# Six chained blocks for 64 tokens: the way to the first attention's weights is rebuilt (loads, constant rows, sines, early keys, flag)

## The chip, the cores and the metric

The kernel runs on one core of one Trainium2 chip. The metric is the device time of one execution in microseconds; the time given for a kernel is the median of its runs. The profile is that of one execution.

## What is computed

64 tokens of width 128 pass six blocks, each added to the stream: a cross attention with a state-space part and an MLP, a gated linear block, a mixture of experts, a second cross attention, a self attention and a second mixture. The change lies in the first:

```python
scores = jnp.einsum('bthd,bghd->bhtg', Q, K) / np.sqrt(DH).astype(np.float32)   # 4 heads x 64 tokens x 6272 context rows
scores = jnp.where(vision_mask[:, None, None, :], scores, -jnp.inf)
topv, topi = jax.lax.top_k(scores, K_TOP)                                         # 32 of 6272
probs = jax.nn.softmax(topv, axis=-1)
attn_mean = attn.mean(axis=1)
c_t = jnp.einsum('btg,bgd->btd', attn_mean, V)
...
dtA = dt[:, None] * A                        # the state-space kernel K: 128 channels x 64 states
dC = C * (jnp.exp(dtA) - 1.0) / A
powers = jnp.exp(dtA[:, :, None] * jnp.arange(L))
K = 2.0 * jnp.einsum('dn,dnl->dl', dC, powers).real
```

`c_t` scales and shifts (FiLM) what goes into and comes out of the convolution with `K`.

## The kernel before

Every engine has its own program, written out by hand; engines meet at named semaphores, and the order within an engine is that of the code. TensorE's helper `one` stands on one line, so all its products have that line (L1047).

The 256 rows (4 heads by 64 tokens) of the scores are two halves of 128 partitions. `SB0` cuts the 6272 columns of a half into 13 banks of 512 (the last has 128). For bank n TensorE multiplies `qq` (queries already multiplied by the key weights) with `ctxT`, the context transposed: 96 rows, row 96 the mask as an addend, row 97 ones. ScalarE writes the mask row piece by piece (`mask_row`, L467) and copies each bank to `scores` (`evac_scores`, L472). VectorE takes the 8 largest of each 128 columns (`chunk_max`, L706) into `cand`, 392 candidates a row. `top32` (L715, L717) draws the 32 largest from them in four rounds, then counts how many candidates reach the 32nd and how many of these were eighth in their chunk (`cnt`, L721, L722, `bad`, L724). If a chunk could have hidden one of the 32, the flag is set and VectorE draws them anew from the whole rows (L759 to L762). The flag goes over TensorE (`rep_ready`, `flag_ps`), is read by VectorE, and `topk_final` follows.

Beside this runs the state-space kernel: angles (`turns`), whole turns taken off (`kint`, partly VectorE L731, L732), one Sin over 24 x 128 elements on ScalarE (L493), exponentials (`mags`), and a chain on GpSimd, which ends in `s4p` and `s4q` (L424, L425, `s4_pq`). TensorE multiplies those (`m1_ps`), VectorE masks the product (`m1`, L779). `project_keys` works at the keys of the later cross attention, bank by bank: one product, then twice what is left after a bf16 copy. Four banks are early, the others fill TensorE's waits in the following stages (`K_AT`).

Then comes the attention in 13 groups of 512 columns: ScalarE's Exp (L540), VectorE's masking and mixing (L789 twice, L792 once a group), TensorE's transposes (L1146) and products with `ctxn`, and the spectrum of the convolution in portions (`SPECTRUM_AT`). Then the FiLM product, and its VectorE result `xm`.

Of the kernel before, what the change touches and what calls it, by code (L numbers as in the profile page):

```python
# [14 lines left out]
U8 = mybir.dt.uint8  # L15
# [33 lines left out]
FILL = {"n3": 2, "acc": 2, "n4T": 1, "v2": 4, "s2": 5, "pT": 2, "o2": 1, "y2": 8, "u6T": 1, "h6T": 2}  # L49
# [16 lines left out]
BLOB_A = {"x": (T, D), "ident": (P, P), "wq0": (D, D), "wkT0": (D, KA), "mask_h0": (P, H0)}  # L66
BLOB_S = {"a_re": (P, D), "a_im": (P, D), "c_re": (P, D), "c_im": (P, D), "log_dt": (P, D),
          "turn0": (P, 1), "mask_h1": (P, H1)}
# [69 lines left out]
def perceiver_kernel(nc, dram, out):  # L138
    with ExitStack() as ctx:
# [8 lines left out]
        blob = {n: sb(n, [P, width(t)]) for n, t in BLOBS.items()}  # L148
# [29 lines left out]
        gmask = ctxn[DC:DC + 1, 0:G // 4].bitcast(U8)  # L178
# [54 lines left out]
        cand, cwork = carve(mid, P, (2, NC * 8), (2, NC * 8))  # L233
        s4p, s4q, g4, _, ge = carve(moe_w1, P, (D, RA), (D, RB), (16, D), (16,), (NC * 8,))
# [3 lines left out]
        turns, kint = carve(late, P, (24, D), (24, D))  # L238
        mags, smore = carve(probs, P, (16, D), (5, D))
# [1354 lines left out]
```

## Time and profile before

| | |
|---|---|
| time before, median of 3 runs | 289.56 us (287.56 to 292.24) |
| time of the profiled execution | 283.66 us |
| its span, first to last instruction | 281.9 us |
| TensorE busy | 233.9 us (83%) |
| VectorE busy | 179.7 us (64%) |
| ScalarE busy | 154.0 us (55%) |
| GpSimd busy | 55.0 us (20%) |
| mean granted TensorE clock | 0.939 |

The shares are means over stages that differ, so the stages have to be read one by one. The profiled execution's 283.66 us lies 1.76 us over its span and under all three runs timed.

### The profile page before, as it was taken

What the parts mean: (1) busy time and instruction counts of PE and PEld (TensorE: products, weight loads), DVE (VectorE), ACT (ScalarE), POOL (GpSimd) and SP (SyncE); (2) the same over time, 40 slices, a digit from 0 to 9 for tenths busy, and PEclk for the clock granted to TensorE, in tenths of its full rate; (3) what the DMA queues carried; (4) which work ended last, traced back from release to release, by engine and by line L of the source; (5) the groups of instructions that cost most, each with busy time, mean ns of one, the idle gap of its engine ahead of it and who ended that gap; (6) DMA issues with size and microseconds to landing.
All of it is one profiled execution on the core that took longest, in us unless ns stands there. A gap on an engine that the chain in (4) does not pass through costs nothing.

```text
span 281.9 us, 5267 instructions
## 1 busy us (share of the span) xinstructions
PE 233.9 (83%) x2071; PEld 142.5 (51%) x2071; DVE 179.7 (64%) x463; ACT 154.0 (55%) x251; POOL 55.0 (20%) x87
## 2 busy tenths in 40 slices
PE   1899398448699888878788999999999998977684
PEld 0334043347498443434558866666666666632223
DVE  2279999789996233436266587777877873054553
ACT  2596996488464178464337565566566656602021
POOL 3889489600400001000023000000000000000120
PEclk9999879757989999799999999999999999989979
DMA  6998400110006650000199899999989995600000
GB/s 186 260 363 192 201 2 0 39 40 0 0 0 227 228 217 2 0 0 1 29 99 131 103 131 114 119 116 115 115 98 109 118 112 188 263 0 2 0 0 5
DMA packets 5389, 27.67 MB, mean 98 GB/s; under 512 B 1995, under 2 KB 2188, under 8 KB 3735
## 3 DMA queue, kind: packets, MB, share of 16 engines
q1 hardware_dynamic: 5365, 27.34, 49.9%
q8 instruction: 16, 0.26, 0.4%
q14 instruction: 8, 0.07, 0.1%
HBM read 17.66 MB, written 0.03 MB: 63 GB/s over the span
## 4 chain that ended last, share of the span: by engine, by line
PE 38%; ACT 5%; DVE 5%; issue 2%; POOL 2%; DVEq 0%; POOLq 0%
PE B L1047 22%; PE A L1047 14%; ACT probs L626 3%; PE B L1367 1%; POOL rstd L359 1%; ACT moe_w L606 0%; POOL ctxn L442 0%; POOL ctxn L440 0%; POOL probs L437 0%; DVE late L1016 0%; PE B L1453 0%; DVE acc L899 0%; DVE probs L979 0%; DVE late L1008 0%; DVE probs L985 0%
## 5 line engine op out<-in xcount | busy, mean ns | idle before, releaser
L939 DVE TENSOR_REDUCE mx<-B 128x1 f32<-128x512 f32 (+1 forms) x104 | 65.0, 656 | 17.7 <-PE B L1047 17.1
L626 ACT ACTIVATE probs<-A 128x896 f32<-128x896 f32 x56 | 50.6, 917 | 26.5 <-PE A L1047 26.2
L359 POOL TENSOR_TENSOR rstd<-ve,mhalf 64x1 f32<-64x1 f32 x10 | 5.5, 550 | 197.1 <-DVE ve L662 171.0
L1047 PE MATMUL B<-probs,scores 128*32 128x128 f32 x736 | 34.0, 280 | 2.5 <-ACT probs L626 2.5
L1047 PE MATMUL A<-ctxT,qq 98*128 98x512 f32 (+1 forms) x52 | 27.5, 689 | 5.6 <-ACT scores L472 4.8
L1047 PE MATMUL B<-scores,moe_w 128*128 128x512 bf16 (+2 forms) x104 | 24.1, 340 | 0.1
L1047 PEld LDWEIGHTS B<-probs,scores 128*32 128x32 f32 x736 | 19.0, 109 | 10.0 <-ACT probs L626 5.8
L1047 PEld LDWEIGHTS A<-ctxT,qq 98*128 98x128 f32 x52 | 11.3, 228 | 22.5 <-issue 10.7
L706 DVE MAX8 mid<-scores 128x8 f32<-128x128 f32 x98 | 19.3, 275 | 4.9 <-ACT scores L472 4.8
L1047 PE MATMUL A<-moe_w 112*128 112x128 bf16 (+2 forms) x146 | 20.2, 284 | 0.0
L789 DVE SCALAR_TENSOR_TENSOR probs<-scores,top,probs 128x512 f32<-128x512 f32 (+1 forms) x26 | 17.6, 720 | 0.0
L1047 PEld LDWEIGHTS A<-moe_w 112*128 112x128 bf16 (+2 forms) x146 | 15.3, 140 | 3.9 <-issue 0.4
L540 ACT ACTIVATE probs<-scores,negm 128x512 f32<-128x512 f32 (+1 forms) x26 | 16.3, 686 | 0.0
L1047 PE MATMUL A<-moe_w,ctxT 112*128 112x128 bf16 x196 | 15.5, 219 | 0.0
L1047 PEld LDWEIGHTS A<-moe_w,ctxT 112*128 112x128 bf16 x196 | 12.5, 97 | 5.4 <-issue 1.6
L472 ACT ACTIVATE scores<-A 128x512 f32<-128x512 f32 (+1 forms) x26 | 13.8, 570 | 2.3 <-PE A L1047 2.1
L1047 PE MATMUL A<-blob_l,ctxT 128*128 128x136 f32 x98 | 13.5, 282 | 0.7 <-ACT scores L553 0.7
L1047 PEld LDWEIGHTS A<-blob_l,ctxT 128*128 128x128 f32 x98 | 12.9, 190 | 2.1 <-ACT scores L553 1.1
L1047 PE MATMUL B<-mid,ctxn 128*96 128x128 f32 x98 | 13.3, 284 | 0.0
L1047 PEld LDWEIGHTS B<-mid,ctxn 128*96 128x96 f32 x98 | 12.2, 173 | 0.0
L1047 PE MATMUL B<-k_early,moe_w 128*128 128x512 bf16 x32 | 10.8, 382 | 0.9 <-DVE moe_w L945 0.6
L502 ACT ACTIVATE scores<-A 128x512 bf16<-128x512 f32 (+1 forms) x9 | 5.1, 566 | 11.7 <-PE A L1047 11.7
(367 smaller groups left out, 379.2 us busy)
## 6 DMA issues: line engine op xcount, KB each, us to landing
ctxT<-scores SPq DMA_DIRECT2D x20, 132.0 KB, 4.7
ctxn<-in_ctxn SPq DMA_DIRECT2D x1, 2352.0 KB, 15.1
moe_w<-in_moe_w SPq DMA_DIRECT2D x1, 2304.0 KB, 9.4
ctxn<-in_moe_w SPq DMA_DIRECT2D x1, 2304.0 KB, 8.5
scores<-in_e_gu SPq DMA_DIRECT2D x1, 2048.0 KB, 7.7
ctxT<-in_ctxT SPq DMA_DIRECT2D x3, 588.0 KB
ctxT<-k_early SPq DMA_DIRECT2D x24, 64.0 KB, 4.4
blob_m<-in_blob_m SPq DMA_DIRECT2D x1, 1467.0 KB, 14.3
```

The costliest lines, as they stand in the source:

```text
L359: nc.gpsimd.tensor_tensor(rstd[:, :], ve[:, :], mhalf[0:T, :], ALU.pow).then_inc(S["rstd_ready"], 1)
L472: A_(scores[:, k * G + s:k * G + s + w], A[:, n % 4, 0:w], ACT.Copy).then_inc(S["scores_evac"], 1)
L502: A_(key_tile(0, n), key_bank(n), ACT.Copy).then_inc(S["k_hi"], 1)
L540: A_(probs[:, (b % RING) * 1024 + k * BANK:(b % RING) * 1024 + k * BANK + w], scores[:, k * G + b * BANK:k * G + b * BANK + w], ACT.Exp, b ...
L626: A_(probs[:, (n % RING) * 1024:(n % RING) * 1024 + w], A[:, 2 * (n % 2):2 * (n % 2) + 2, :].rearrange("p a b -> p (a b)")[:, 0:w], ACT.Ex ...
L706: last = V.max(cand[:, k, 8 * c:8 * c + 8], scores[:, k * G + c * P:k * G + (c + 1) * P])
L789: last = V.scalar_tensor_tensor(e[k], scores[:, k * G + b * BANK:k * G + b * BANK + w], top[:, k, TOPK - 1:TOPK], e[k], ALU.is_ge, ALU.mult)
L939: V.tensor_reduce(mx[:, m, t:t + 1], bank[:, 0:SB0[t][1]], AX_X, ALU.max).then_inc(S["max_used"], 1)
L1047: return mm(out_, lhsT, rhs, start=start, stop=stop)
L1367: last = mm(o1_ps[:, 2 * m + h, :], accs[:, m % 2, h * T:(h + 1) * T], W["sel_o"][:, at + 9 * h:at + 9 * h + 9], start=False, stop=True, s ...
```

## The change

- **Loads.** All on SyncE's queue, in another order: a small blob `blob_x` (the tokens, an identity of 64), the mask, `blob_s`, `blob_a`, then `ctxT` in cuts of 2, 3, 4 and 4 banks with `blob_c`, `rows` and `tmask` between the second and the third, then `blob_m`, `blob_l` and, without a wait, `ctxn`. `ctxT` has 96 rows instead of 98. The load `pad` (735 KB) is gone.
- **Rows from 96 up set on chip.** VectorE, GpSimd and ScalarE each fill a third of rows 96 to 127 of `ctxT` with ones; ScalarE turns the mask (now 32 x 196) into addends with one instruction and sends them to row 96 by a DMA from its own queue. The product that added the mask's row to `qq` (`e_mask`) is gone, and so are the four `mask_row` instructions.
- **Clock fillers.** TensorE multiplies ones 9 times before the first transpose, and once after it and each of the two products of the queries.
- **Chunks of 196** instead of 128 columns: 32 chunks, 256 candidates a row.
- **Sines** in four pieces (1024 elements; an absolute value, 1152 and 1152 elements), spread behind banks 10 to 16; cosines from the absolute value. 17 angles instead of 24. The exponentials stand ahead of the first bank. GpSimd's chain is shortened, part of it before the sines are there.
- **Keys:** three banks early instead of four; the third's last step behind the flag, the fourth bank joins the stage after the FiLM product.
- **Flag.** TensorE sums the counts themselves, so `bad` and the copy `rz` go. ScalarE computes the Exp of the first group before the flag is known; the softmax sums and the masking of `m1` move behind the first group's L789.

```diff
-SPECTRUM_AT = {0: (0, 4), 3: (4, 6), 4: (6, 8), 5: (8, 10), 6: (10, 12), 7: (12, 14), 8: (14, 16)}
-K_EARLY = 4
-K_AT = {"early": (0, 6), "film": (4, 5), "xf": (5, 6), "y": (6, 8), "up": (8, 9), "mlp": (9, 11), "gla": (11, 12), "moe": (12, 14),
+SPECTRUM_AT = {2: (0, 4), 3: (4, 6), 4: (6, 8), 5: (8, 10), 6: (10, 12), 7: (12, 14), 8: (14, 16)}
+K_EARLY = 3
+K_AT = {"early": (0, 4), "flag": (4, 5), "film": (3, 5), "xf": (5, 6), "y": (6, 8), "up": (8, 9), "mlp": (9, 11), "gla": (11, 12), "moe": (12, 14),
...
-SIN_AT, TURNS_AT = 14, 3
+ROUND_AT, INV_AT = 2, 4
+SIN_AT = {10: "q", 12: "abs", 14: "sin", 16: "cos"}
...
+            act.wait_ge(S["const_ready"], 1)
+            n = ones_cuts[3] - ones_cuts[2]
+            A_(ctxT[DC:P, ones_cuts[2]:], onec[DC:P, 0:1].to_broadcast([P - DC, n]), ACT.Copy).then_inc(S["mask_row"], 1)
+            act.wait_ge(S["ld_gmask"], 16)
+            A_(mask_f, gmask, ACT.Copy, scale=-NEG, bias=NEG).then_inc(S["mask_row"], 1)
+            act.wait_ge(S["mask_row"], 4)
+            act.dma_start(ctxT[DC:KM, :], mask_f).then_inc(S["ld_mask"], 16)
...
-            link(tt(kint[:, 0:8, :], turns[:, 0:8, :], al, ALU.mult))
-            link(tt(kint[:, 8:16, :], turns[:, 8:16, :], be, ALU.mult))
-            link(tt(kint[:, 16:24, :], kint[:, 0:8, :], kint[:, 8:16, :], ALU.add))
-            tt(s4p[:, :, :].rearrange("p d l -> p l d"), kint[:, 16:24, :], mags[:, 0:8, :], ALU.mult).then_inc(S["s4_pq"], 1)
-            tt(s4q[:, :, :].rearrange("p d l -> p l d"), turns[:, 16:24, :], mags[:, 8:16, :], ALU.mult).then_inc(S["s4_pq"], 1)
+            tt(cosb[:, 0:8, :], cosb[:, 0:8, :], al, ALU.mult)
+            link(tt(kint[:, 0:8, :], kint[:, 0:8, :], be, ALU.mult))
+            link(tt(cosb[:, 0:8, :], cosb[:, 0:8, :], kint[:, 0:8, :], ALU.add))
+            tt(s4p[:, :, :].rearrange("p d l -> p l d"), cosb[:, 0:8, :], mags[:, 0:8, :], ALU.mult).then_inc(S["s4_pq"], 1)
...
+            V.memset(quarter[:, :], float(np.pi / 2.0))
             V.memset(onec[:, :], 1.0).then_inc(S["const_ready"], 1)
+            V.memset(ctxT[DC:P, ones_cuts[0]:ones_cuts[1]], 1.0).then_inc(S["mask_row"], 1)
+            V.memset(qq0[DC:KM, :], 1.0)
...
-            dve.wait_ge(S["scores_evac"], 2 * len(SB0))
-            V.tensor_scalar_add(rz0[:, :], bad[:, :], 0.0).then_inc(S["rep_ready"], 1)
             dve.wait_ge(S["flag_ps"], 1)
-            link(V.tensor_reduce(flagf[:, 0:1], B[1][0:1, 0:2], AX_X, ALU.add))
+            link(V.tensor_reduce(flagf[:, 0:1], B[1][0:1, 0:4], AX_X, ALU.add))
```

VectorE in the first half of the scores, before: chunk maxima (MAX into `mid`, 8 a row), the work on the angles (`late`), the first steps of `top32`.

```order
L706 MAX mid<-scores 128x8 x12
L731 TENSOR_SCALAR late<-late 128x2048
L732 TENSOR_TENSOR late<-late 128x2048
L734 RECIPROCAL moe_w<-moe_w 128x128
L706 MAX mid<-scores 128x8 x37
L715 MAX top<-mid 128x8
L717 MATCH_REPLACE mid<-top,mid 128x392
```

The same place after the change:

```order
L710 TENSOR_SCALAR late<-late 128x1152
L720 MAX mid<-scores 128x8 x5
L710 TENSOR_SCALAR late<-late 128x1024
L720 MAX mid<-scores 128x8 x5
L751 RECIPROCAL moe_w<-moe_w 128x128
L753 TENSOR_SCALAR neg_id<-blob_c 128x128
L720 MAX mid<-scores 128x8 x22
L736 MATCH_REPLACE mid<-top,mid 128x256
```

49 maxima of 128 columns become 32 of 196, the subtraction over 2048 elements has gone to GpSimd, and `neg_id` has come in from the start of the program.

VectorE from the last count to the flag, before (`cnt` holds the counts, `bad` and `rz` what TensorE sums, `flagf` that sum):

```order
L722 TENSOR_REDUCE cnt<-moe_w 128x1
L724 TENSOR_TENSOR bad<-cnt 128x1
L740 TENSOR_SCALAR rz<-bad 128x2
L742 TENSOR_REDUCE flagf<-B 1x1
L743 TENSOR_SCALAR flag<-flagf 1x1
```

And after:

```order
L741 TENSOR_REDUCE cnt<-B 128x1
L742 TENSOR_REDUCE cnt<-B 128x1
L759 TENSOR_REDUCE flagf<-B 1x1
L760 TENSOR_SCALAR flag<-flagf 1x1
```

The two instructions between the count and the sum are gone.

TensorE from the FiLM product (`late,cT`) to the transform of its result (`xm,blob_m`), before; `ctxT,blob_l` is the first product of a bank of keys, `scores,neg_id` takes off a bf16 copy:

```order
L1047 MATMUL B<-late,cT 64x512
L1047 MATMUL A<-ctxT,blob_l 128x512
L1047 MATMUL B<-xm,blob_m 65x128 x2
L1087 MATMUL A<-scores,neg_id 128x512
L1047 MATMUL B<-mid,blob_m 64x128 x4
```

And after:

```order
L1067 MATMUL B<-late,cT 64x512
L1067 MATMUL A<-ctxT,blob_l 128x512 x2
L1108 MATMUL A<-scores,neg_id 128x512
L1067 MATMUL B<-xm,blob_m 65x128 x2
L1108 MATMUL A<-scores,neg_id 128x512 x2
L1067 MATMUL B<-mid,blob_m 64x128 x4
```

A second first product and one step that waits for ScalarE's copy now stand between the FiLM product and the transform, and one step more between the transform and the inverse.

## Rows read from the trace of the kernel before

**Rows 1.** Stretches: us, busy us of each engine (instructions), PEclk, DMA share, GB/s.

```profile
61.80:93.60 31.80, 28.00 (x183) 23.99 (x183) 26.65 (x44) 18.26 (x33) 3.00 (x5) 0.87 0.19 72
```

**Rows 2.** Timeline, 0 to 22 us: start us, us, engine, line, what [idle before <-releaser].

```profile
0.85 0.27 DVE L682 MEMSET onec<- 128x256 f32 x1 [0.85 <-PEq L1586]
...
3.38 0.29 DVE L660 BATCH_NORM_STATS2 st<-blob_a 64x6 f32<-64x128 f32 x1 [1.78 <-DMA blob_a<-in_blob_a]
...
5.16 0.22 DVE L689 TENSOR_SCALAR nt<-x 64x128 f32<-64x128 f32 x1
...
8.48 1.17 PE L1047 MATMUL B<-onec,rows 1*98 1x256 f32 x2
...
8.83 1.48 ACT L467 ACTIVATE ctxT<-ctxn 1x1536 f32<-1x1536 uint8 x1 [3.67 <-DMA ctxT<-in_ctxT]
...
10.45 8.70 PE L1047 MATMUL A<-ctxT,qq 98*128 98x512 f32 x14 [0.80 <-ACT ctxT L467]
```

**Rows 3.** Stretches again, the first and some later banks of the scores.

```profile
10.40:13.00 2.60, 2.55 (x3) 1.17 (x4) 0.00 (x0) 1.77 (x2) 2.19 (x8) 1.00 1.03 260
...
22.00:25.00 3.00, 3.00 (x10) 1.42 (x9) 3.00 (x17) 2.04 (x5) 3.00 (x1) 1.00 0.96 152
```

**Rows 4.** Timeline, VectorE's rows of the first half and its top 32.

```profile
17.53 1.21 DVE L731 TENSOR_SCALAR late<-late 128x2048 f32<-128x2048 f32 x1
...
18.77 2.29 DVE L732 TENSOR_TENSOR late<-late 128x2048 f32<-128x2048 f32 x1
...
20.98 0.95 DVE L734 RECIPROCAL moe_w<-moe_w 128x128 f32<-128x128 f32 x1
...
21.84 7.19 DVE L706 MAX8 mid<-scores 128x8 f32<-128x128 f32 x37
...
29.07 0.57 DVE L715 MAX8 top<-mid 128x8 f32<-128x392 f32 x1
...
35.19 9.57 DVE L706 MAX8 mid<-scores 128x8 f32<-128x128 f32 x49
```

**Rows 5.** Timeline, the state-space work on GpSimd and ScalarE.

```profile
8.13 0.30 POOL L378 TENSOR_SCALAR late<-scores 128x128 f32<-128x128 f32 x1
...
16.86 0.37 POOL L380 TENSOR_SCALAR late<-scores,blob_s 128x128 f32<-128x128 f32 x1
...
25.75 1.28 ACT L493 ACT_TABLE_LOAD   x1
...
28.81 2.76 ACT L493 ACTIVATE late<-late 128x3072 f32<-128x3072 f32 x1 [1.77 <-POOL late L390]
...
51.96 2.37 POOL L425 TENSOR_TENSOR moe_w<-late,probs 128x1024 f32<-128x1024 f32 x1
```

**Rows 6.** Timeline, VectorE from the last count to the second attention group.

```profile
50.68 1.34 DVE L724 TENSOR_TENSOR bad<-cnt 128x1 f32<-128x1 f32 x1
...
52.05 2.31 DVE L740 TENSOR_SCALAR rz<-bad 128x2 f32<-128x2 f32 x1
...
56.14 0.17 DVE L763 TENSOR_SCALAR negm<-top 128x2 f32<-128x2 f32 x1 [1.18 <-issue]
...
58.46 1.28 DVE L779 TENSOR_TENSOR moe_w<-A,blob_s 128x512 f32<-128x512 f32 x2
...
61.77 1.41 DVE L789 SCALAR_TENSOR_TENSOR probs<-scores,top,probs 128x512 f32<-128x512 f32 x2
```

**Rows 7.** Timeline, after the FiLM product.

```profile
96.36 1.12 PE L1047 MATMUL A<-ctxT,blob_l 128*128 128x512 f32 x2
...
97.42 0.65 PE L1047 MATMUL B<-xm,blob_m 64*65 64x128 f32 x4
97.52 0.60 ACT L502 ACTIVATE scores<-A 128x512 bf16<-128x512 f32 x1 [5.34 <-PE A L1047]
```

**Rows 8.** DMA issues: what, queue, count, KB each, median us from issue to landing.

```profile
ctxT<-k_early SPq DMA_DIRECT2D x24, 64.0 KB, 4.4
...
tmask<-in_tmask SPq DMA_DIRECT2D x1, 0.1 KB, 12.3
```

More of the change, by code:

```diff
@@ L24 @@
 NC = G // P
+KM = DC + 1
 KA = DC + 2
+CH = 196
+NCH = G // CH
 H0, DH0 = 4, 32
@@ L374, in _ @@
+            for l in range(8):
+                last = ts(turns[:, l, :], sth[:, :], float(RB * l) / (2.0 * np.pi), 0.0, ALU.mult, ALU.add)
+            last.then_inc(S["s4_turns"], 1)
+            for l in range(8):
+                last = ts(turns[:, 9 + l, :], sth[:, :], float(l) / (2.0 * np.pi), W["turn0"], ALU.mult, ALU.add)
+            last.then_inc(S["s4_turns"], 1)
+            tt(g4[:, 0, :], W["a_re"], W["a_re"], ALU.mult)
             link(tt(g4[:, 1, :], W["a_im"], W["a_im"], ALU.mult))
@@ L375, in _ @@
             tt(g4[:, 2, :], g4[:, 0, :], g4[:, 1, :], ALU.add).then_inc(S["s4_inv"], 1)
-            for l in range(8):
-                nc.gpsimd.tensor_scalar(turns[:, l, :], stt_[:, :], float(RB * l), 0.25, ALU.mult, ALU.add)
-                nc.gpsimd.tensor_scalar(turns[:, 8 + l, :], stt_[:, :], float(RB * l), 0.0, ALU.mult, ALU.add)
-                last = nc.gpsimd.tensor_scalar(turns[:, 16 + l, :], stt_[:, :], float(l), W["turn0"], ALU.mult, ALU.add)
-            last.then_inc(S["s4_turns"], 1)
@@ L522, in _ @@
             keys_at("early")
-            for k in range(2):
-                act.wait_ge(S["negm0"], k + 1)
-                A_(ztop[:, k, :], top[:, k, :], ACT.Exp, bias=negm0[:, k:k + 1], accum_out=z0[:, k:k + 1])\
-                    .then_inc(S["z0_ready"], 1)
-            act.wait_ge(S["s4_pq"], 2)
-            act.wait_ge(S["topk_final"], 1)
+            act.wait_ge(S["top1_ready"], 2)
+            link(A_(negm0[:, :], top[:, :, 0], ACT.Copy, scale=-1.0))
             def evac_attn(b):
@@ L535, in _ @@
             for b, cs in enumerate(GROUPS):
+                if b == 1:
+                    keys_at("flag")
+                    act.wait_ge(S["topk_final"], 1)
+                    for k in range(2):
+                        A_(ztop[:, k, :], top[:, k, :], ACT.Exp, bias=negm0[:, k:k + 1], accum_out=z0[:, k:k + 1])\
+                            .then_inc(S["z0_ready"], 1)
+                if b == 2:
+                    act.wait_ge(S["s4_pq"], 2)
                 for k in range(2):
@@ L703, in chunk_max @@
                 dve.wait_ge(S["scores_evac"], n + 1)
-                for i in range(w // P):
-                    c = s // P + i
-                    last = V.max(cand[:, k, 8 * c:8 * c + 8], scores[:, k * G + c * P:k * G + (c + 1) * P])
+                for c in range(NCH):
+                    if s < CH * (c + 1) <= s + w:
+                        last = V.max(cand[:, k, 8 * c:8 * c + 8], scores[:, k * G + c * CH:k * G + (c + 1) * CH])
                 last.then_inc(S["scores_max"], 1)
@@ L1097, in project_keys @@
                         key_minus(i - 1, 0, "k_hi", "k_rest")
-            pe.wait_ge(S["ld_l"], 32)
+            pe.wait_ge(S["ld_l"], 16)
             pe.wait_ge(S["const_ready"], 2)
             project_keys("early")
-            pe.wait_ge(S["rep_ready"], 1)
-            one(B[1][0:1, 0:2], onec[:, 0:1], bad[:, :]).then_inc(S["flag_ps"], 1)
+            pe.wait_ge(S["rep_ready"], 2)
+            one(B[1][0:1, 0:4], onec[:, 0:1], cnt[:, :]).then_inc(S["flag_ps"], 1)
+            project_keys("flag")
+            pe.wait_ge(S["ld_m"], 16)
+            one(A[0:DC, 2, :], W["wvT0"], W["film_w"]).then_inc(S["wcf_ps"], 1)
             pe.wait_ge(S["s4_pq"], 2)
```

305 lines of the change are left out of this document (154 added, 151 removed).

## The prediction

> **What bounds the kernel now.** I read the timeline up to 100 us first, because everything that the diff touches lies there, then the busy time of each engine by stretches. Three things are to be seen. In the attention proper, from 61.8 to 93.6 us, VectorE is busy 26.65 of 31.80 us [rows 1]; its groups follow one another every 2.1 us, so an earlier first group moves all that follows. Up to there VectorE carries the chain too: it takes maxima without a pause from 21.84 to 29.03 us (37 in 7.19 us), draws the top 32 until 35.2, takes 49 maxima in 9.57 us, and draws again [rows 4]. And at the end of that chain two tiny instructions take 1.34 and 2.31 us; both end when a multiplication of GpSimd ends, the second at 54.36 beside the last one, which runs from 51.96 to 54.33 [rows 5, 6]. The first half starts at 10.45 us [rows 2]. The mark I work towards is the first L789 of the second group, at 61.77 us [rows 6], because on both sides of the change the masking of `m1` is done ahead of it.
>
> **The start of the scores.** The layer norm began at 3.38 us, when its load was there [rows 2]. VectorE now first fills a third of the rows: 2176 columns. A fill of 256 columns took 0.27 us [rows 2], so 2.3 us by the mean and less if part of the 0.27 is fixed; I take 2.2, with 0.3 for the filling of one row of `qq`. The norm then begins near 4.2, 0.8 later. Against that: the copy `nt` between the norm and the transpose goes (0.3 from start to start), and the product with the mask's row (1.1) [rows 2]. The clock: the granted clock reads 1.00 (2.4 GHz) in both stretches, yet 3 of the first products of the scores fill 2.55 us, 0.85 each, and ten later fill 3.00, 0.3 to 0.43 each [rows 3]; twice the time is what the lower level, 1.2 GHz, would give. Nothing ran on TensorE ahead of them but a few small products. With twelve fillers I take the query's products at half their time, 1.0 us off the chain, and the scores at full pace from the first bank. The wait for `mask_row` (0.2) goes as well. Sum: 10.45 + 0.8 - 0.3 - 1.1 - 1.0 - 0.2 = 8.65 us.
>
> Two things can be later. GpSimd's fill has no row: if a column costs what VectorE's does it ends at 2.9, at twice that at 5. ScalarE's fill of 2048 columns costs 2.0 by the 1.48 us for 1536 [rows 2]; behind a table load (1.28) it ends at 4.1, the mask at 4.5. So the mask's DMA leaves between 4.6 and 5.2. How long it takes beside the queue of SyncE no row shows. Nearest are copies from one place on chip to another, 64 KB in 4.4 us on a filled queue, and the 128 bytes of `tmask`, 12.3 us behind the context [rows 8]. It holds 25 KB and has a queue to itself, so I take a little under the former, 3.5 us, which just fits 8.65; the latter is a rival below. The context is no limit: before, the first 1.2 MB were there at 8.83 [rows 2], and now 0.76 MB precede the first two banks.
>
> **First half.** GpSimd set 24 angles in 9.1 us, from 8.13 to 17.2, 0.38 each [rows 5]. Nine now come first, near 9.9, the other eight at 13. VectorE takes whole turns off 1152 and 1024 elements: at 1.21 us for 2048 that is 0.7 and 0.6; the 2.29 us subtraction is GpSimd's. A maximum of 128 columns costs 0.195 us (9.57/49), one of 392 costs 0.57 [rows 4]; for 196 that gives 0.26 to 0.29, and I take 0.27, 8.7 us a half instead of 9.57. So VectorE: 0.7 to 10.7, five maxima to 12.0, a wait for the angles, 0.6 to 13.6, five maxima to 15.0, the reciprocal (0.95) to 15.9. Then `neg_id`, a copy of the kind of the `rz` that waited for GpSimd [rows 6]. GpSimd is then in a subtraction of 1152 elements (2.7 us by 2.37 for 1024 [rows 5]), from 14.5 to 17.2, so VectorE resumes at 17.4. 22 maxima more end at 23.4.
>
> The Trainium skill ("SBUF — State Buffer", Who interferes with whom) says that a copy or `tensor_scalar` in a two-port mode and a GpSimd instruction exclude each other for the whole instruction. By that rule, the trace agrees: L740 waits out L425. Were it false, `neg_id` would cost 0.2 us and the first half end at 23.2, at the limit that comes next.
>
> That limit is the sine. ScalarE's banks up to the eleventh are done at 19.3; then a table load (1.28) and 1024 elements (1.0 by 2.76 for 3072) [rows 5] end at 21.7, and banks 11 and 12 are there at 22.6, their maxima at 23.2. TensorE is faster: 12.25 banks at 0.85 us from 8.65 end at 19.1, near 20.4 with a wait for the third cut. I take 23.4 for 29.07, **5.7 us** off.
>
> **Top 32, second half, flag.** Seven steps of `top32` over 256 instead of 392 columns: by 0.57 - 0.195 over 264 columns, at most 0.19 each, by proportion 0.2; I take 0.15, with the comparison and the count 1.35, and 0.25 for `bad` and `negm`: 6.1 becomes 4.5, **1.6** off. The second half's maxima run without a wait (ScalarE holds three sine pieces and ten banks by 33.5, ahead of VectorE's need from 27.9 on): 9.6 becomes 8.7, **0.9** off. From its end to what TensorE sums took 9.6 us, 44.76 to 54.36 [rows 4, 6]; now 4.5, since the counts go straight there and the two blocked instructions are gone: **5.1** off. `rep_ready` comes at 23.4 + 4.5 + 8.7 + 4.5 = 41.1 us. The flag's round trip stays 1.95 us (54.36 to 56.31 [rows 6]): `topk_final` at 43.05.
>
> From there to the mark it was 5.46 us (56.31 to 61.77). Now: L789 twice 1.4, the sums 1.1, L792 0.75, `m1` 1.28 (all as before), 4.55 us, since the Exp of the first group no longer comes after: **0.9** off. The mark falls at 47.6 instead of 61.77, together **14.1 us** earlier.
>
> **GpSimd's chain beside it.** The sines end at 28.5. Nine small steps follow (4.2) and four large ones at 2.4 (2.37 and the step to the next [rows 5]): `s4_pq` at 42.3. TensorE's 16 instructions on it took 3.8 us, so `m1_ps` at 46.1; VectorE reaches `m1` at 46.3. The two tie. TensorE's other work ahead (three banks of keys, 33.5 to 40.5) is hidden by VectorE's 8.7 and 4.5; what is queued behind TensorE's wait for `s4_pq` is the first transpose, not due before 46.3. Each microsecond that GpSimd is later goes to the mark at once.
>
> **After the mark.** The attention keeps its pace and is priced at nothing: the four spectrum products moved to the third group (2.1 us) find TensorE idle before the sixth, where VectorE has its side work. SyncE's later loads hang on events that move along. After the FiLM product a second first product (1.1) and a step that waits for ScalarE's copy (0.6) stand ahead of the transform. That started at 97.42, right behind the one product [rows 7]; now 97.4 + 0.9 for the second, the copy of the first done at 98.1, the step to 98.6: **1.3** later, and 0.2 for one step more in the next stage. I take +1.5; between 0 (if later waits take it up) and 3.
>
> **Sum.** 14.1 - 1.5 = 12.6 us. On the profiled execution: 283.66 - 12.6 = 271.1 us, span 269.3. Against the median of the runs, 289.56, it gives **277 us**, 4.3% less. The profiled execution lay 5.9 under that median, and the three runs spread over 4.7 us; about 2% is what a measurement of this kernel can tell from no change.
>
> **Rivals.** (a) *The mask's transfer is late.* It goes from 32 rows to one, while 3 MB stand in SyncE's queue. If it were served only after the context, the scores would start at 17 instead of 8.65. All loads being there, VectorE would run 11.1 us from 18 and end the half near 29: 6 us of the gain are lost, 283 us. It is the case of `tmask` [rows 8]. For it speaks that the DMA engines are busy 1.03 of that stretch [rows 3]; against it the queue of its own. The Trainium skill ("DMA: Bandwidth & Descriptors", Queues, rings and completion order) has each DMA engine take turns between the queues by packets; by that rule the transfer waits for about one packet, and no row here shows it. (b) *GpSimd becomes the bound.* Its steps are chained and it shares something with VectorE. If the first angles come 2 us later and each long subtraction waits for VectorE, `s4_pq` is 3 us later: 280 us. (c) *The fast path gives way: slower.* With chunks of 196, one chunk that holds 8 of a row's 32 largest is enough to set the flag. Then VectorE draws 32 anew from 6272 columns: 16 passes over the whole row; at 0.57 for 392 columns 9 us each, 146 us, and the time is above 400 us. In the reference's own inputs the fullest chunk of 196 holds 7, so it decides at one more. In rows drawn evenly it would happen in 4 of 100 inputs, with 128 columns in 0.3. (d) *The gain is given back* in the attention, if TensorE, now with the spectrum bunched and a low clock, falls behind, and in the stages after: 4 us, 281 us. (e) *More comes:* the maxima at 0.26, the half not stopped by the sine, keys absorbed: 3 us, 274 us.
>
> **How the numbers follow.** Forecast, within 2.5 us of 277: 0.5; (e) 0.15; (b) and (d) 0.2; (a) 0.1; (c) 0.02; no effect for reasons not seen 0.03. The range 271.5 to 283.5 us leaves out (c), part of (a) and what lies under (e). Faster by over 2% needs less than 283.8 us: 0.93; the same 0.05; slower 0.02.
>
> **What would show it.** The first product of the scores at 8 to 9.5 us and 0.43 us an instruction from the start; the first step of `top32` at 23 to 24; no VectorE instruction on a small tile over 1 us near the flag; the sum on TensorE near 41; GpSimd's last large multiplication ending near 42; the second group's L789 near 47.6; the FiLM product 14 us earlier than 95.36 and the transform 3.3 instead of 2.1 us behind it. It would be wrong if the mask lands after 10 us, if the sine holds bank 11 beyond 23, or if GpSimd ends after 44.

## The result, and the profile after

| | before | after |
|---|---|---|
| median time, same chip | 289.0 us (284.4 to 292.4, 10 runs) | 278.49 us (276.39 to 281.08, 10 runs) |
| ratio | | 0.971 (95% interval 0.9644 to 0.9776) |
| profiled execution | 283.66 us | 278.85 us |
| its span, mean granted clock | 281.9 us, 0.939 | 277.0 us, 0.938 |

By the ratio the change makes the kernel 2.9% faster (2.2 to 3.6%); 4.3% and 277.0 us were forecast. The forecast saw a gain of 12.6 us against the profiled execution, and the profile shows 4.9. Of the missing 7.7 us, 5.1 lie in the part that was changed and 2.6 behind it. A ratio here compares fast runs with fast runs, so it need not be the quotient of the medians.

The page's shares of busy time say little, as before: TensorE 87 instead of 83%, GpSimd 17 instead of 20%.

```profile
PE 240.2 (87%) x2081; PEld 143.4 (52%) x2081; DVE 173.4 (63%) x424; ACT 152.3 (55%) x253; POOL 48.0 (17%) x73
```

What counts is the timeline. This is the start of the changed kernel (start us, us, engine, line, what, and in brackets the idle time before and what ended it), the counterpart of [rows 2]:

```profile
1.22 4.02 PE L1067 MATMUL A<-onec 128*128 128x512 bf16 x9 [1.22 <-DVE onec L689]
...
1.68 1.87 DVE L690 MEMSET ctxT<- 32x2176 f32 x1 [0.51 <-issue]
...
4.35 0.60 ACTq L470 DMA_DIRECT2D ctxT<-acc  x1
...
4.43 0.29 DVE L666 BATCH_NORM_STATS2 st<-blob_x 64x6 f32<-64x128 f32 x1
...
8.48 1.17 PE L1067 MATMUL B<-scores,blob_a 128*96 128x256 f32 x2
...
9.68 0.42 DVE L706 COPY qq<-B 96x256 f32<-96x256 f32 x1 [1.26 <-PE B L1067]
...
11.19 15.49 PE L1067 MATMUL A<-ctxT,qq 97*128 97x512 f32 x30 [1.12 <-issue]
```

The fill took 1.87 us and the norm began at 4.43, near the 4.2 foretold. But the queries' last product still took 1.17 us, with eleven of the twelve fillers ahead of it, and `qq` is ready at 10.10 us. Then TensorE waits 1.12 us more. The page shows "issue" there; the only thing that its next instruction waits for beside `qq` and the context is the mask's transfer. It was issued at 4.35 and landed 6.7 us later, at 11.05 (DMA issues; KB, us to landing):

```profile
ctxT<-acc ACTq DMA_DIRECT2D x1, 24.5 KB, 6.7
```

So the scores start at 11.19 instead of 8.65, and later than before (10.45). ScalarE's copies of the banks, VectorE's `neg_id` and the sine, the counterparts of [rows 3 to 5]:

```profile
13.27 0.60 ACT L483 ACTIVATE scores<-A 128x512 f32<-128x512 f32 x1 [3.40 <-PE A L1067]
...
14.97 0.60 ACT L483 ACTIVATE scores<-A 128x512 f32<-128x512 f32 x1 [1.11 <-PE A L1067]
...
16.68 0.60 ACT L483 ACTIVATE scores<-A 128x512 f32<-128x512 f32 x1 [1.11 <-PE A L1067]
...
17.91 0.60 ACT L483 ACTIVATE scores<-A 128x512 f32<-128x512 f32 x1 [0.63 <-PE A L1067]
...
19.76 2.36 POOL L396 TENSOR_TENSOR late<-late 128x1024 f32<-128x1024 f32 x1
...
20.20 2.00 DVE L753 TENSOR_SCALAR neg_id<-blob_c 128x128 bf16<-128x128 f32 x1
...
23.91 0.60 ACT L483 ACTIVATE scores<-A 128x512 f32<-128x512 f32 x1 [0.26 <-PE A L1067]
...
24.53 1.28 ACT L488 ACT_TABLE_LOAD   x1
...
25.82 1.06 ACT L488 ACTIVATE late<-late 128x1024 f32<-128x1024 f32 x1
...
26.79 0.75 ACT L483 ACTIVATE scores<-A 128x512 f32<-128x512 f32 x2
...
27.40 1.16 DVE L720 MAX8 mid<-scores 128x8 f32<-128x196 f32 x4 [0.44 <-ACT scores L483]
...
28.59 0.43 DVE L729 MAX8 top<-mid 128x8 f32<-128x256 f32 x1
```

Banks come 1.70 us apart until 16.68, then after 1.23, then 0.86 apart: TensorE works at half pace for three and a half banks (before it was at half pace in its first products too [rows 3]). Behind bank 10 (copied from 23.91) ScalarE loads the table and takes the first sine, then copies banks 11 and 12, whose maxima VectorE is waiting for. `top32` begins at 28.59; 23.4 was foretold, and before it was 29.07 [rows 4].

From there to the second group's L800, on VectorE, GpSimd and TensorE, against [rows 4 to 6]:

```profile
33.09 8.53 DVE L720 MAX8 mid<-scores 128x8 f32<-128x196 f32 x32
...
44.20 2.37 POOL L430 TENSOR_TENSOR moe_w<-late,probs 128x1024 f32<-128x1024 f32 x1
...
46.53 0.15 DVE L759 TENSOR_REDUCE flagf<-B 1x1 f32<-1x4 f32 x1 [0.28 <-PE B L1067]
...
46.82 1.91 PE L1067 MATMUL A<-blob_m 128*96 128x512 f32 x2
...
48.53 3.31 PE L1067 MATMUL A<-moe_w 128*128 128x128 f32 x16
...
51.88 1.29 DVE L810 TENSOR_TENSOR moe_w<-A,blob_c 128x512 f32<-128x512 f32 x2 [0.66 <-PE A L1067]
...
53.09 1.40 DVE L800 SCALAR_TENSOR_TENSOR probs<-scores,top,probs 128x512 f32<-128x512 f32 x2
```

No small VectorE instruction is long any more; the mark stands at 53.09 instead of 61.77, 8.7 us earlier (14.1 foretold). Then the FiLM product and the transform, against [rows 7]:

```profile
86.55 1.07 PE L1067 MATMUL B<-late,cT 96*64 96x512 f32 x2 [0.31 <-DVE cT L828]
...
89.68 0.65 PE L1067 MATMUL B<-xm,blob_m 64*65 64x128 f32 x4
...
95.16 0.34 DVE L673 TENSOR_SCALAR hn<-xt,mv,rstd 64x128 f32<-64x128 f32 x1 [0.67 <-POOL rstd L368]
```

The product is 8.8 us earlier than before, `hn` 7.5 (102.68 before): the key steps put in cost 1.3. The rest goes in stages that the change doesn't touch. Busy time by stretches (us, busy us of TensorE, its weight loads, VectorE, ScalarE, GpSimd, granted clock, DMA share, GB/s), the stretch from `vT` to the last expert's product, in the changed kernel:

```profile
113.40:126.90 13.50, 12.55 (x80) 5.95 (x79) 5.59 (x23) 6.78 (x13) 0.00 (x0) 0.87 0.00 0
```

The same work in the kernel before:

```profile
121.00:132.90 11.90, 10.95 (x80) 5.54 (x79) 5.58 (x23) 6.68 (x13) 0.00 (x0) 1.00 0.00 1
```

The same 80 instructions keep TensorE busy 12.55 us at a granted clock of 0.87 and 10.95 at 1.00, and the stretch is 1.6 us longer. With 0.9 more by 142.6 us the lead of 7.6 us at `vT` has shrunk to 5.1; it is 4.9 at the end.

### The profile page after: what moved, and what is told of

The parts are those of the page before. It is cut to its first block, busy times and chain, and to the rows that moved or that the text cites. A ratio compares the mean times of both kernels' runs of the same rounds, so it can differ in the third digit from the quotient of the medians.

```text
span 277.0 us, 5232 instructions
## 1 busy us (share of the span) xinstructions
PE 240.2 (87%) x2081; PEld 143.4 (52%) x2081; DVE 173.4 (63%) x424; ACT 152.3 (55%) x253; POOL 48.0 (17%) x73
## 4 chain that ended last, share of the span: by engine, by line
PE 39%; ACT 5%; DVE 5%; issue 2%; POOL 1%; DVEq 0%; POOLq 0%
PE B L1067 23%; PE A L1067 15%; ACT probs L632 3%; PE B L1391 1%; POOL rstd L368 1%; ACT moe_w L612 0%; POOL ctxn L447 0%; POOL ctxn L445 0%; DVE late L1036 0%; PE B L1477 0%; DVE acc L919 0%; DVE late L1028 0%; DVE probs L1005 0%; DVE mx L959 0%; DVE probs L999 0%
## 5 line engine op out<-in xcount | busy, mean ns | idle before, releaser
L1067 PE MATMUL B<-scores,moe_w 128*128 128x512 bf16 (+1 forms) x112 | 27.3, 344 | 0.5 <-DVE mx L959 0.4
L1067 PE MATMUL A<-ctxT,qq 97*128 97x512 f32 (+1 forms) x52 | 25.2, 640 | 2.0 <-issue 1.1
L720 DVE MAX8 mid<-scores 128x8 f32<-128x196 f32 x64 | 17.6, 346 | 5.5 <-ACT scores L483 5.5
L1067 PEld LDWEIGHTS A<-ctxT,qq 97*128 97x128 f32 x52 | 10.4, 211 | 17.6 <-issue 12.3
L800 DVE SCALAR_TENSOR_TENSOR probs<-scores,top,probs 128x512 f32<-128x512 f32 (+1 forms) x26 | 17.6, 720 | 0.1
L1067 PE MATMUL A<-onec 128*128 128x512 bf16 x40 | 14.8, 487 | 1.2 <-DVE onec L689 1.2
L1067 PEld LDWEIGHTS A<-blob_l,ctxT 128*128 128x128 f32 x98 | 13.6, 199 | 2.1 <-issue 1.2
L1067 PE MATMUL A<-blob_l,ctxT 128*128 128x136 f32 x98 | 14.1, 290 | 0.2 <-ACT scores L559 0.2
L1067 PE MATMUL A<-ctxT,blob_l 128*128 128x512 f32 (+1 forms) x22 | 12.1, 639 | 0.0
```

Source lines behind the costliest of these rows:

```text
L720: last = V.max(cand[:, k, 8 * c:8 * c + 8], scores[:, k * G + c * CH:k * G + (c + 1) * CH])
L800: last = V.scalar_tensor_tensor(e[k], scores[:, k * G + b * BANK:k * G + b * BANK + w], top[:, k, TOPK - 1:TOPK], e[k], ALU.is_ge, ALU.mult)
L1067: return mm(out_, lhsT, rhs, start=start, stop=stop)
```

## The experiments

Where no count is given, the time is one run; all edits are to the changed kernel, but for the first and the seventh. "Mark" is the first L800 (L789 before) of the second group. The ten times of the changed kernel reach from 276.4 to 281.1 us, so a single time doesn't tell such edits apart, and the profiles are read up to the mark.

**e1, the kernel before once more.** No edit.

> The kernel before, unchanged, profiled once more. Theory (the trace of before that was shown happened to be a lucky execution in its later stages): the mark, the first masking of the second attention group, stands again at 61.8 us, within 0.3, while the stretch from the first product of the mixture of experts to the end, 159.0 us in the first trace, is 1 to 4 us longer. Rival (the change itself costs the 3.8 us that the trace lost behind the mark): that stretch is again 159.0 within 0.5. The timed ratio is 1 within its interval.

Ratio 1.0024 (0.9971 to 1.0076); the profiled execution has a span of 285.3 us at a clock of 0.916. Its mark is at 61.91, 0.14 from the first one's, and `c2T`, just ahead of the FiLM product, at 93.74 against 93.61. All 3.4 us more lie behind: the way to the mark repeats closely, and what follows varies with the clock. The execution in the profile of before was a short one.

**e2, no mask transfer** (the mask isn't applied to the scores).

```diff
-            act.dma_start(ctxT[DC:KM, :], mask_f).then_inc(S["ld_mask"], 16)
...
-            pe.wait_ge(S["ld_mask"], 16)
+            pe.wait_ge(S["mask_row"], 4)
```

> Left out: the mask's transfer into row 96, so the mask isn't applied. Theory A (the scores wait for that transfer, which landed 6.7 us after its issue at 4.35): the first product of the scores starts at 10.1 to 10.3 instead of 11.19, right behind the copy of qq, and the mark of the second group moves from 53.09 by about 1 us to 52.0. Theory B (the wait of 1.1 us is for the first cut of the context): it stays at 11.2 and so does the mark.

280.96 us. The first product of the scores starts at 10.15, right behind `qq`, the mark at 52.32. The 1.1 us wait is the transfer's; of it 0.8 reach the mark. The first banks still come 1.7 us apart.

**e3, no fillers ahead of the scores.**

```diff
-FILL = {"x0": 9, "x0T": 1, "q0": 1, "qq0": 1, "n3": 2, ...
+FILL = {"n3": 2, ...
```

> The twelve clock fillers before the scores taken out. Theory A (they never raised the clock: nine of them took 0.45 us each and the first three banks still took 1.7 us each): the first banks keep 0.85 us an instruction, the first score product starts at 11.2 and the mark is at 53.1 within 0.4; perhaps the clock rises later by a bank, then up to 0.9 later. Theory B (they gave part of the clock): the banks at half pace become four or five, and the mark comes at 54 to 55.

282.34 us. The transfer landed only after 8.2 us this time, so the scores start at 12.62. The copies of the banks again come 1.7 us apart up to 18.11, and full pace is reached no later than in the changed kernel by much, near 18 instead of near 17.3 us (the next copy is at 18.98):

```profile
14.70 0.60 ACT L483 ACTIVATE scores<-A 128x512 f32<-128x512 f32 x1 [4.84 <-PE A L1067]
...
18.11 0.60 ACT L483 ACTIVATE scores<-A 128x512 f32<-128x512 f32 x1 [1.11 <-PE A L1067]
```

In these executions the twelve fillers of the change brought no pace to the scores.

**e4, more of them** (21 instead of 12).

```diff
-FILL = {"x0": 9, "x0T": 1, "q0": 1, "qq0": 1, "n3": 2, ...
+FILL = {"x0": 12, "x0T": 2, "q0": 2, "qq0": 5, "n3": 2, ...
```

> Fillers 12, 2, 2 and 5 instead of 9, 1, 1 and 1, so that TensorE has hardly a pause from 1.2 us to the scores. Theory A (the clock stayed at its lower level because of the pause of 1.3 us ahead of the first transpose and those after it): the scores run at 0.43 us an instruction from the first bank; the three slow banks (2.6 us) are won, and the sine's bank comes 2.6 us earlier unless GpSimd's angles are the later; the mark moves to 51 to 52. Theory B (TensorE is not what the first half waits for): the banks are fast but the mark stays at 53.1 within 0.4, because VectorE loses its time to neg_id and the wait for the angles. If the fillers hold up the query's chain, the first score product starts later than 11.2.

280.05 us, median of 4; ratio 0.9817 (0.9736 to 0.9899). The transfer took 7.5 us, the scores started at 11.93, yet every bank came at full pace:

```profile
13.06 0.60 ACT L483 ACTIVATE scores<-A 128x512 f32<-128x512 f32 x1 [3.20 <-PE A L1067]
...
13.92 0.60 ACT L483 ACTIVATE scores<-A 128x512 f32<-128x512 f32 x1 [0.26 <-PE A L1067]
...
50.07 1.41 DVE L800 SCALAR_TENSOR_TENSOR probs<-scores,top,probs 128x512 f32<-128x512 f32 x2
```

TensorE still idles 1.20 us ahead of the first transpose and 2.05 us, for the mask, ahead of the scores. The queries' last product now takes 0.67 us instead of 1.17 and is done at 8.80 instead of 9.65; full pace is worth 0.85 us there, but the scores wait for the mask all the same. Bank 10 is copied at 21.64 instead of 23.91, `top32` begins at 26.32, the wait ahead of `m1` is gone, and the mark is 3.0 us earlier. The profiled execution's span is 274.0. The four times don't set it apart from the changed kernel.

**e5, the longer fill, and the sines later** (behind banks 12, 13, 15 and 17).

```diff
-SIN_AT = {10: "q", 12: "abs", 14: "sin", 16: "cos"}
+SIN_AT = {12: "q", 13: "abs", 15: "sin", 17: "cos"}
```

> On the kernel with more fillers: the sine pieces stand behind banks 12, 13, 15 and 17 instead of 10, 12, 14 and 16. Theory A (in the first half VectorE waits for the banks behind the first sine piece): the first step of top32 starts near 25.2 instead of 26.3. Theory B, which goes with it (GpSimd's chain, which starts from the last sine, ties with VectorE at m1): the last large multiplication ends 0.5 to 1.5 us later than at 44.3, and the mark doesn't move to the front in spite of the earlier top 32: 49.8 to 51. Rival: GpSimd has slack, then the mark comes at 49.0.

280.38 us. `top32` begins at 25.84, 2.68 us behind the copy of bank 10 (at 23.16) instead of 4.68: the sine was what held it. But the 0.5 us that `top32` is earlier than in e4 have become 1.6 us later at the mark, 51.64:

```profile
44.29 2.37 POOL L430 TENSOR_TENSOR moe_w<-late,probs 128x1024 f32<-128x1024 f32 x1
...
45.46 2.41 DVE L800 SCALAR_TENSOR_TENSOR probs<-scores,top,probs 128x512 f32<-128x512 f32 x2
...
46.72 3.67 PE L1067 MATMUL A<-moe_w 128*128 128x128 f32 x16 [1.78 <-POOL moe_w L430]
```

The flag (at 43.78) is 2.8 us earlier than in the changed kernel, but `s4_pq` comes at 46.66, as late as there. TensorE waits 1.78 us for it, VectorE 0.95 for `m1`, and L800 itself took 2.41 us instead of 1.41, with L430 running: GpSimd has become the bound. The Trainium skill ("SBUF — State Buffer", Who interferes with whom) says that a VectorE instruction with two inputs in SBUF contends with a GpSimd instruction that reads it; by that rule, the trace agrees, with 1.0 us.

**e6, the longer fill, and `neg_id` behind the first `top32`.**

```diff
-                    dve.wait_ge(S["ld_rows"], LD_ROWS)
-                    V.tensor_scalar(neg_id[:, :], W["ident"], -1.0, None, ALU.mult).then_inc(S["const_ready"], 1)
...
+            dve.wait_ge(S["ld_rows"], LD_ROWS)
+            V.tensor_scalar(neg_id[:, :], W["ident"], -1.0, None, ALU.mult).then_inc(S["const_ready"], 1)
```

> On the kernel with more fillers: neg_id behind the first top 32 instead of in the first half. Theory A (the sine's bank sets the end of the first half, so the 0.7 to 2.0 us that neg_id takes there are hidden): the first step of top32 starts within 0.3 of 26.3, the mark is within 0.4 of 50.1. Rival (neg_id is on the path): 0.7 us earlier in both.

278.37 us, mark 52.65. The numbers expected were missed because the pace didn't hold this time, with the same fillers: the first banks came 1.2 to 1.7 us apart and bank 10 was copied at 23.24. `top32` began 4.67 us behind that. In the changed kernel it is 4.68 with a `neg_id` of 2.00 us ahead of it, in e4 4.68 with one of 0.69, here 4.67 with none. `neg_id` isn't on the path; the bank-10-to-sine chain is.

**e7, the kernel before with chunks of 196**, nothing else.

```diff
+CH = 196
+NCH = G // CH
...
-                for i in range(w // P):
-                    c = s // P + i
-                    last = V.max(cand[:, k, 8 * c:8 * c + 8], scores[:, k * G + c * P:k * G + (c + 1) * P])
+                for c in range(NCH):
+                    if s < CH * (c + 1) <= s + w:
+                        last = V.max(cand[:, k, 8 * c:8 * c + 8], scores[:, k * G + c * CH:k * G + (c + 1) * CH])
```

> On the kernel before, one part alone: chunks of 196 columns instead of 128. The maxima of a half take 8.5 us instead of 9.6, top 32 with the counts 4.7 instead of 6.1. Theory A (VectorE alone carries the way to the attention): the mark comes 4 to 4.5 us before 61.8. Theory B (GpSimd's s4_pq at 54.3 and TensorE's 3.8 us on it hold m1, which VectorE masks ahead of the first group at 58.46): the mark stays at 61.3 to 61.9, because m1 comes no earlier; the part alone buys nothing.

287.48 us, against 288.62 for before on the same chip. `top32` begins at 28.48 (0.6 earlier), but the flag and the mark are where they were:

```profile
51.93 2.37 POOL L427 TENSOR_TENSOR moe_w<-late,probs 128x1024 f32<-128x1024 f32 x1
52.02 2.31 DVE L742 TENSOR_SCALAR rz<-bad 128x2 f32<-128x2 f32 x1
...
54.61 0.15 DVE L744 TENSOR_REDUCE flagf<-B 1x1 f32<-1x2 f32 x1 [0.28 <-PE B L1049]
...
61.54 1.41 DVE L791 SCALAR_TENSOR_TENSOR probs<-scores,top,probs 128x512 f32<-128x512 f32 x2
```

`rz` again starts as GpSimd's last multiplication does and ends with it. VectorE's shorter work buys nothing while GpSimd's chain is long.

**e8, the longer fill, and the key steps one place later.**

```diff
-... "film": (3, 5), "xf": (5, 6), "y": (6, 8), "up": (8, 9), ...
+... "film": (3, 4), "xf": (4, 5), "y": (5, 7), "up": (7, 9), ...
```

> On the kernel with more fillers: the late keys start with one bank behind the FiLM product instead of two, and the rest moves by one stage until the MLP, where two are made as before. Theory A (the second first product there holds up the transform, 1.1 to 1.3 us): the transform follows the FiLM product by 2.1 instead of 3.1 us, and the norm hn after it is 1.2 us earlier; of this 0.3 to 1.0 is left at the third transpose (vT), since the stage behind the MLP's first products now has two banks. Rival (TensorE is full in these stages and only shifts the wait): nothing is left at vT. In the timed ratio the gain over the kernel before is 2.0 to 4%.

278.08 us, median of 6; ratio 0.9566 (0.9445 to 0.9687). The transform follows the FiLM product by 2.06 us, as in the kernel before, and `hn` by 7.32 instead of 8.62 in e4. But the values `vT` of the gated block come 28.5 us behind the product, against 26.95 in e4. Two things are in it. In the stage that now has two key steps (`up`) VectorE waits 4.14 us for TensorE where it waited 2.30 in e4, and with that the lead over e4 is gone (97.67 against 97.65; timeline of e8):

```profile
97.67 0.28 DVE L852 TENSOR_TENSOR xt<-xt,B 64x128 f32<-64x128 f32 x1 [4.14 <-PE B L1067]
```

And from 101.0 to 111.5 us the granted clock is 0.66, where the changed kernel has 0.81 over the same instructions. The step pushed back is paid for by the wait. Whether the lower clock belongs to it is not shown: this execution was the longest of the six.

**e9, the changed kernel with chunks of 128 again.**

```diff
+WM = P
+NM = G // WM
...
-                for c in range(NCH):
-                    if s < CH * (c + 1) <= s + w:
-                        last = V.max(...)
+                for c in range(NM):
+                    if s < WM * (c + 1) <= s + w:
+                        last = V.max(...)
```

> On the changed kernel, one part undone: chunks of 128 columns again (49 maxima and 392 candidates a half). Theory (with GpSimd's chain shortened, VectorE is now on the way, where before it was hidden behind m1): the first half ends as before within 0.7, since it waits for the banks behind the sine; the first top 32 takes 1.4 us more, the second half's maxima 1.0 to 1.1, the second top 32 1.4; the mark moves from 53.1 to 56.5 to 57.2, after a correction for the start of bank 10. Rival (m1 still sets the mark): under 1 us.

279.44 us. Bank 10 was copied at 23.08, 0.83 earlier than after; the flag came at 49.21 and the mark at 55.16. From bank 10 on that is 3.5 us more to the flag and 2.9 to the mark. GpSimd ends at 45.74, well ahead:

```profile
43.36 2.38 POOL L432 TENSOR_TENSOR moe_w<-late,probs 128x1024 f32<-128x1024 f32 x1
```

With e7: the wider chunks are worth 2.9 us at the mark of the changed kernel and nothing, within 0.4 us, at that of the kernel before. The rest of the change has its mark 6.6 us earlier without them (55.16 against 61.77). What GpSimd's shorter chain, or the flag's shorter way, is worth by itself no run shows.

**e10, the longer fill, and SyncE holds the second cut of the context back until the mask has landed.**

```diff
+                if i == 1:
+                    sp.wait_ge(S["ld_mask"], 16)
```

> On the kernel with more fillers: SyncE issues the second and later cuts of the context only when the mask's transfer has landed. Theory A (the transfer takes 6.7 us and more because it shares the DMA engines with the context's loads): it lands within 3 to 4.5 us of its issue at 4.35, by 9, the first score product starts at 10.1 to 10.5, behind the copy of qq, instead of 11.9, and the mark comes 1 to 1.7 us earlier than 50.1, if the clock is up from the first bank. Theory B (it waits for what is already queued, the blobs and the first cut): it lands after 10.5 again. The second cut is then issued at 8 to 9 and is there at 11 to 12, up to 0.5 us after TensorE wants it.

283.89 us. With the second cut and all that follows it held back, the transfer took 3.5 us, what I had foretold, and the scores start at 9.71 (DMA issues of e10):

```profile
ctxT<-acc ACTq DMA_DIRECT2D x1, 24.5 KB, 3.5
```

Then TensorE waits for the second and the third cut (timeline):

```profile
12.73 2.84 PE L1069 MATMUL A<-ctxT,qq 97*128 97x512 f32 x6 [1.14 <-DMA ctxT<-in_ctxT]
...
18.44 1.81 PE L1069 MATMUL A<-ctxT,qq 97*128 97x512 f32 x3 [2.86 <-DMA ctxT<-in_ctxT]
```

After the second wait its banks come at up to 1.7 us again, bank 10 is copied at 25.59, and the mark is at 55.06. The early start is paid for twice, in the context and in the clock.

**e11, the longer fill, and four early key banks again.** The step that leaves the FiLM stage is moved ahead of the attention.

```diff
-K_EARLY = 3
-K_AT = {"early": (0, 4), "flag": (4, 5), "film": (3, 5), ...
+K_EARLY = 4
+K_AT = {"early": (0, 5), "flag": (5, 6), "film": (4, 5), ...
...
-                if n == 3:
+                if n == K_EARLY + 3:
```

> On the kernel with more fillers: four banks of keys early again, the fourth's last step behind the flag. Theory A (ScalarE and TensorE have room for it before the flag, and the fourth bank is what costs 1.1 to 1.3 us behind the FiLM product): the mark stays at 50.1 within 0.4, the transform follows the FiLM product by 2.1 us instead of 3.1, and vT stands 25.7 us behind the FiLM product, as in the kernel before, instead of 26.9. Rival (ScalarE's first Exp pair now comes after topk_final): the mark 0.5 to 1.5 us later, nothing won.

275.33 us, median of 4 (272.81 to 278.15); ratio 0.9676 (0.9569 to 0.9783); profiled span 271.0 us. The mark is at 49.87, the transform follows the FiLM product by 2.06 us, and `vT` by 24.1 instead of 26.9.

**e12, the same kernel again, in five rounds.**

> The same kernel as e11 (longer fill ahead of the scores, four early key tiles), timed again in five rounds, since e11's four times reach from 272.8 to 278.2 us and don't yet separate it from the changed kernel (278.5 us, 0.971 of before). Theory A (the first attention's start is bound by TensorE's pace, and the fourth early key tile brings the film product forward): the first score banks again 0.86 us apart, bank 10's eviction start near 21.3, top32's first step 4.68 us behind it, the mark near 49.9, the FiLM stage near 83.3 and the values near 107.5; median 274 to 276.5 us, ratio 0.957 to 0.968. Theory B (e11's times were chance, and the fill doesn't hold the clock in most executions): in the profiled execution two or three of the first banks stand 1.7 us apart as in the changed kernel, the mark lies at 51.5 or later, and the ratio is 0.971 or above.

273.99 us, median of 6 (270.1 to 278.02); ratio **0.9463 (0.9365 to 0.9561)**, below the changed kernel's interval. But e11 is the same kernel, and its interval overlaps the changed kernel's and not this one: such intervals are too narrow by what lies between two occasions of timing, and how much the two edits together are worth stays open. In its profiled execution (span 271.6) full pace stayed only after two slow banks, so bank 10 was copied at 23.07 and the mark is at 51.51, as theory B had it; the ratio is better than either theory said. The keys' part repeats: the FiLM product starts at 84.97, `hn` at 92.29 and `vT` at 109.12.

`hn` follows the FiLM product by 7.32 us (8.6 after), and `vT` follows `hn` by 16.8 (18.3 after). The latter is clock, and doesn't come from the edit alone: e3 and e9, with three early banks, and e1, the kernel before, have 16.8 us too, and the profile of before has 18.4. The same 61 instructions of TensorE, first in the changed kernel:

```profile
97.00:113.40 16.40, 13.84 (x61) 6.51 (x60) 6.25 (x25) 11.08 (x21) 1.62 (x3) 0.90 0.00 1
```

In e12, and in the kernel before:

```profile
94.10:109.10 15.00, 12.42 (x61) 6.19 (x61) 6.25 (x25) 11.18 (x21) 1.62 (x3) 1.00 0.01 1
...
104.50:121.10 16.60, 13.99 (x61) 6.74 (x61) 6.25 (x26) 11.18 (x21) 1.62 (x3) 0.90 0.00 1
```

## Why the forecast held, and which of its steps didn't

- **The step that failed is the first half, "5.7 us off".** It gave 0.5 (29.07 to 28.59). Two terms of the start were mis-sized. *The scores start at 11.19, not 8.65:* the queries' products didn't run at full pace (I took 1.0 us off, there was nothing: 1.17 before and after; in e4, where they did, it is 0.85), the 0.3 for `nt` didn't come (2.12 us from the norm's start to the transpose, 2.15 before), the norm was 0.2 later, and the transfer took 6.7 us where I took 3.5, the largest value that still fitted; e2 puts its wait at 1.1 us, e10 its duration at 3.5 when the rest of SyncE's queue is held back. This is rival (a) in small: not 17 us, and not on a free path either. *The first banks run at half pace,* where I took full pace from the first (three and a half banks, 0.86 too much each, 3.0 us). The 2.5 and the 3.0 make the 5.2 us that `top32` came late, but for 0.3. e3 shows that the fillers of the change did next to nothing to them, e4, e8 and e11 that more of them can. All three signs of being wrong that the prediction named came: the mask at 11.05, bank 11 behind the sine at 26.79, GpSimd's end at 46.57.
- The Trainium skill ("DMA: Bandwidth & Descriptors", Queues, rings and completion order) has each DMA engine change queues at a packet's end; by that rule a busy second queue does slow the transfer, and e10 against the rest (3.5 us against 6.7 to 8.2) agrees. That it costs about one packet's wait was my reading, and fell. Which part of the 3.2 to 4.7 us is waiting for turns and which is something else no run shows.
- **The sine as the limit of the first half** held: `top32` starts 4.67 or 4.68 us after bank 10's copy in e6 and e4 and in the changed kernel, whatever `neg_id` costs, and 2.68 after it in e5, where the sine comes later. That VectorE would wait there was right, with 0.44 us. `neg_id` waited for GpSimd as foretold (2.00 us, ending as L396 does), and it cost nothing, since the sine came later than I had it.
- **`top32`, second half, flag** came out as summed: 4.5 us a half, 8.53 for the maxima (8.7), from their end to the sum on TensorE 4.7 (4.5), the round trip 1.9; from there to the mark 4.9 (4.55). These are 8.2 of the 8.7 us at the mark: the gain on VectorE is real, and e9 shows 2.9 to 3.5 of it as that of the wider chunks. The largest part, 5.0 us from the end of the maxima to the sum, is read from the two traces alone; no run undoes it by itself.
- **The tie between VectorE and GpSimd** was not what the changed kernel met. I had `s4_pq` at 42.3; it came at 46.57, since the sines moved with the late start, and still nothing waited for it: TensorE, behind the flag, took it up at 48.53, 2.0 us later. `m1` waited 0.66 us for TensorE, because the product ahead of it (from 46.82, in the kernel before done long ahead of the flag) took 1.91 us at a granted clock of 0.50, against 1.07 before. The other side of the tie is there all the same: e5 takes VectorE's part earlier alone, and GpSimd holds the mark. e7 shows the same on the kernel before.
- **After the mark** the attention kept its pace (8.7 us at the mark, 8.8 at the FiLM product), and the FiLM stage cost 1.3 for the 1.5 foretold. That more would be lost after it, rival (d), came true in its second half only: 2.6 us between `hn` and the end, 2.4 of them by 154 us, in stages with the same instructions and a lower granted clock (0.87 against 1.00). I had priced this at nothing. 1.5 of it go with the fourth key bank (last section); the other 1.2 are within what two executions of the kernel before differ by there.
- **The total** of 277.0 for 278.49 us is nearer than its parts, and in part by luck. The sum lacked 5.4 us at the mark and 2.6 behind it. But I set it against 283.66, a short execution of the kernel before, and carried the difference over to the median; e1 shows that such an execution owes some 3.4 us to the clock in later stages. The medians differ by 10.5 us, near the 12.6 foretold, but the ratio, 2.9%, is only some 8.4 us, and the 4.3% forecast lie outside its interval.

## What to carry to other kernels

Where two engines end together, price a change by what the other engine would leave standing: the wider chunks alone bought nothing on the kernel before, and a flag 0.5 us earlier bought nothing in e5. A small transfer with a queue of its own still shares the DMA engines with the large loads of another queue; give it the duration of a shared one, and start from the instruction that waits for it. Before a saving is set against one profiled execution, run the old kernel again: here two executions of the same kernel differ by 3.4 us, where the profiles of the change differ by 4.9, and all of it lies behind the part under study.

## What the runs showed that I had not expected

- More fillers raised the clock each time and didn't keep it up each time. In all seven executions with 21 of them the queries' last product took 0.67 us (1.17 in the changed kernel) and the first bank came at full pace (in e5 but for its end). In e4, e8 and e11 the pace stayed; in e5, e6 and e12 the granted clock then fell to 0.50 for two banks. The wait ahead of the scores doesn't tell the two apart: 2.05, 1.50 and 1.85 us where it stayed, 1.87, 1.94 and 1.79 where it fell. In e10 full pace outlasted a wait of 1.14 us and was lost after one of 2.86. With twelve fillers, e9 had it in the queries' first products and lost it before the scores.
- The granted clock tells half pace in one case and not in the other. It reads 0.50 in e12's slow banks (the first line; e4's, at full pace, the second), but 1.00 in the changed kernel's first bank (the third), though its products took twice the time of later ones:

```profile
12.80:16.00 3.20, 3.20 (x5) 1.12 (x5) 1.50 (x6) 1.19 (x2) 1.91 (x5) 0.50 1.04 235
...
12.80:16.00 3.20, 3.20 (x9) 1.47 (x8) 2.08 (x7) 2.16 (x4) 1.91 (x5) 1.00 1.04 236
...
11.20:13.80 2.60, 2.60 (x3) 1.12 (x4) 0.00 (x0) 0.53 (x1) 2.21 (x7) 1.00 1.05 242
```

  Where TensorE had not yet been at full pace since the program's start (here before, after, e1, e2, e3 and e7), the durations of equal instructions tell the clock, and the column doesn't.
- Keeping the fourth key bank ahead of the attention took 1.3 us of waits out of the FiLM stage: from the FiLM product to `hn` it is 7.3 us in the kernel before, e1, e7, e11 and e12, and 8.6 with three early banks (but for e8). A further 1.5 us go with it by the clock. From `hT`, the transpose behind `hn`, to `rs`, the sum of the first mixture's two weights, the instructions are the same in both kernels. Before:

```profile
103.92 0.34 DVE L827 TENSOR_SCALAR hT<-B,blob_m 128x64 f32<-128x64 f32 x1 [0.91 <-PE B L1196]
...
128.31 0.16 DVE L881 TENSOR_TENSOR rs<-r 128x1 f32<-128x1 f32 x1
```

  After:

```profile
96.41 0.34 DVE L847 TENSOR_SCALAR hT<-B,blob_m 128x64 f32<-128x64 f32 x1 [0.91 <-PE B L1220]
...
122.28 0.16 DVE L901 TENSOR_TENSOR rs<-r 128x1 f32<-128x1 f32 x1
```

  There the kernel before, e1, e11 and e12, with four early banks, take 24.4 us, and eight executions with three (after, e2 to e6, e9 and e10) 25.5 to 26.0; e8, which moves keys into this stretch, takes 29.7. e7, with four early, took 27.2 and doesn't fit. Between before and after the 1.5 us lie behind `vT`, and there they are the clock's (12.55 us at 0.87 against 10.95 at 1.00). Why the clock is lower behind the longer FiLM stage no run shows.
